# Another division of transposes, lookahead and bias in a linear-attention and quantized-FFN kernel

### Which function is being tuned?

```python
# layer 0: chunked linear attention, 16 heads of 64, chunks of 64 tokens
q, k, v = split(layernorm(x) @ W_qkv)
k = layernorm_per_head(k)
scores = where(causal, q_c @ k_c.T, 0)
y = S @ q_c + scores @ v_c ;  S = S + v_c.T @ k_c
x = x + layernorm(y @ W_o)
# layer 1: FFN with weights quantized to -1, 0, 1 and activations to 8 bits
wq, sw = round(w / mean(|w|)), ...        # one mean over all of w1, one over w2
h = layernorm(x) * gamma + beta
h = gelu((act_quant(h) @ w1q.T) / (sx * sw1) + b1)
x = x + layernorm((act_quant(h) @ w2q.T) / (sx2 * sw2) + b2)
```

### Which lines change?

- Q is computed with features on partitions, for two tiles at once, every second iteration (64 matmuls of 256 columns). ScalarE copies it from PSUM to `qf`; no DMA transpose of Q.
- K is turned by 8 TensorE transposes of 128x128 into PSUM and copied out by ScalarE; no DMA transpose of K. Quantized pieces are still turned by DMA, through 3 buffers where there were 4.
- The first norm runs 3 tiles ahead where it was 2, with 4 buffers of `h1f` (2 before) and 5 of `xs` (4 before).
- In the FFN stage ScalarE writes `b1` times a per-token scale into PSUM, and the matmuls add to it; the matmul of four rows and the splitting of `b1` into two bfloat16 parts go.
- A third of the absolute sums moves from ScalarE to VectorE; the centring of `wo` moves from GpSimd to VectorE; at the start the K weights are loaded ahead of the V and Q weights.
- PSUM slots are numbered anew: Q now stands behind V, so that an output projection is followed by K and then by the scores.

```diff
-            for s in slabs:
-                n = nF(t, s)
-                PE.wait_ge(s_fr[n % 3], before(n))
-                for h in range(2):
-                    b = 2 * s + h
-                    g = b % 4
-                    PE.matmul(half(n, h), lhsT=xf[32 * g:32 * g + 4, 8, :],
...
+                PE.wait_ge(s_seed, 4 * t + s + 1)
...
+        def proj_q(u):
+            for g in range(2):
+                n = nQ(u, g)
+                PE.wait_ge(s_fr[n % 3], before(n))
+                for m in range(4):
+                    f0 = (4 * g + m) * 128
+                    for kk in range(8):
+                        mi = PE.matmul(pair(n)[:, m * 256:(m + 1) * 256]
+                                       .rearrange("p (a n) -> p a n", a=2),
+                                       lhsT=wq[:, kk, f0:f0 + 128],
+                                       rhs=h1f[:, u % 4:u % 4 + 2, kk, :],
+                                       start=(kk == 0), stop=(kk == 7),
+                                       skip_group_check=True)
+                mi.then_inc(s_Q, 1)
+
+        def turn_k(u):
+            PE.wait_ge(s_fr[nK(u) % 3], emptied(nK(u)))
+            if turn_no["K", u] > 0:
+                PE.wait_ge(s_tout, turn_no["K", u])
+            for j in range(8):
+                mi = PE.transpose(PT[:, j * 128:(j + 1) * 128],
+                                  kt[:, u % 2, j * 128:(j + 1) * 128], ident[:])
+            mi.then_inc(s_turn, 1)
...
             if u < T:
                 PE.wait_ge(s_h1tp[u % 2], 16 * (u // 2 + 1))
-                proj(u, nK(u), 1024, s_K)
...
+                proj(u, nK(u), wk, s_K)
...
-                proj(u, nQ(u), 0, s_Q)
...
             if t >= 0:
-                PE.wait_ge(s_ktp[t % 2], 16 * (t // 2 + 1))
-                PE.wait_ge(s_qtp[t % 2], 16 * (t // 2 + 1))
+                PE.wait_ge(s_tout, turn_no["K", t] + 1)
+                for g in range(2):
+                    PE.wait_ge(s_fr[nQ(t, g) % 3], emptied(nQ(t, g)))
                 scores(t, 0)
                 scores(t, 1)
...
             if u < T:
-                proj(u, nV(u), 2048, s_V, (1,))
...
+                proj(u, nV(u), wv, s_V, (1,))
+                if u % 2 == 0:
+                    if u == 0:
+                        PE.wait_ge(s_qld, 16)
+                    PE.wait_ge(s_h1tp[1], 16 * (u // 2 + 1))
+                    proj_q(u)
+                turn_k(u)
+            if t >= 0:
+                out_proj(t)
...
+        def q_out(u, g):
+            n = nQ(u, g)
+            A.wait_ge(s_Q, u + g + 1)
+            A.copy(out=qf[:, :, 4 * g:4 * g + 4, :],
+                   in_=pair(n)[:].rearrange("p (m a n) -> p a m n", m=4, a=2)
+                   ).then_inc(s_fr[n % 3], 2)
...
+        def seed(t, s):
+            n = nF(t, s)
+            if t == 0 and s == 0:
+                A.wait_ge(s_b1, 16)
+            A.wait_ge(s_xq1, t + 1)
+            A.wait_ge(s_fr[n % 3], before(n))
+            A.activation(out=pair(n)[:], in_=b1b[:, s * 1024:(s + 1) * 1024],
+                         func=AF.Identity, scale=c1(ss1, t % 2)).then_inc(s_seed, 1)
...
+        def piece_sum_v(p):
+            q = place[p]
+            buf, s_ld = piece_buf(q)
+            V.wait_ge(s_ld, piece_landed(q))
+            V.tensor_reduce(out=c1((acc1, acc2)[p[1]], p[2]), in_=buf, axis=AX.X, op=ALU.add,
+                            apply_absolute_value=True).then_inc(s_absv, 1)
...
-            t, u, f = i, i + 1, i + 2
+            t, u, f = i, i + 1, i + 3
...
-                SP.dma_start_transpose(out=kf[:, u % 2], in_=kt[:, u % 2]
-                                       ).then_inc(s_ktp[u % 2], 16)
...
-                SP.dma_start_transpose(out=qf[:, u % 2], in_=qt[:]).then_inc(s_qtp[u % 2], 16)
```

More of the change, by code:

```diff
@@ L19 @@
 NWP = 32
+NX = 5
 def build(NT=4096):
@@ L64, in build @@
     O_SC = O_SBD + 2048
[L65 to L76, removed]
+    O_PC = O_SC + 4096
+    O_MASK = O_PC + 16384
+    O_IDENT = O_MASK + 256
+    O_ONES = O_IDENT + 256
+    O_ST = O_ONES + 512
+    assert O_ST + 1792 <= SB_BYTES
+    wq = at("wq", O_WQKV, [8, 1024], BF16)
+    wk = at("wk", O_WQKV + 16384, [8, 1024], BF16)
+    wv = at("wv", O_WQKV + 32768, [8, 1024], BF16)
     wo = at("wo", O_WO, [8, 1024], BF16)
@@ L150, in build, with nQ @@
     PM = PZ[:, 0:512]
+    PT = PM.bitcast(BF16)
     PSS = PZ[:, 512:1024]
+    slots = itertools.count()
+    slot = {}
+    for i in range(-1, T):
+        t, u = i, i + 1
+        for key in ([("K", u)] if u < T else [("F", 0, 0), ("F", 0, 1)]):
+            slot[key] = next(slots)
+        if t >= 0:
+            slot["SC", t, 0] = next(slots)
+            slot["SC", t, 1] = next(slots)
+        slot[("V", u) if u < T else ("F", 0, 2)] = next(slots)
+        if t >= 0:
+            slot["Y", t] = next(slots)
+        if u < T and u % 2 == 0:
+            slot["Q", u, 0] = next(slots)
+            slot["Q", u, 1] = next(slots)
+        if t >= 0:
+            slot["WO", t] = next(slots)
+    slot["F", 0, 3] = next(slots)
+    for t in range(1, T):
+        for j in range(4):
+            slot["F", t, j] = next(slots)
     def nK(t):
-        return 0 if t == 0 else 3 + 7 * (t - 1)
-    def nQ(t):
-        return 1 if t == 0 else 3 + 7 * (t - 1) + 1
+        return slot["K", t]
+    def nQ(t, g):
+        return slot["Q", t - t % 2, g]
     def nV(t):
-        return 2 if t == 0 else 3 + 7 * (t - 1) + 4
+        return slot["V", t]
     def nSC(t, g):
-        return 3 + 7 * t + 2 + g
+        return slot["SC", t, g]
     def nY(t):
-        return 3 + 7 * t + 5
+        return slot["Y", t]
     def nWO(t):
-        return 3 + 7 * t + 6
+        return slot["WO", t]
     def nF(t, s):
-        if t == 0:
-            return 3 + 7 * (T - 1) + (0, 1, 4, 7)[s]
-        return 3 + 7 * T + 1 + 4 * (t - 1) + s
+        return slot["F", t, s]
     def pair(n):
@@ L193, in before @@
         return 2 * (n // 3) - 1 + h
-    s_xld = [sem(f"x_loaded{i}") for i in range(4)]
-    s_xst = [sem(f"x1_stored{i}") for i in range(4)]
-    s_ost = [sem(f"out_stored{i}") for i in range(4)]
+    s_xld = [sem(f"x_loaded{i}") for i in range(NX)]
+    s_xst = [sem(f"x1_stored{i}") for i in range(NX)]
+    s_ost = [sem(f"out_stored{i}") for i in range(NX)]
     s_kld = [sem(f"wk_loaded{i}") for i in range(8)]
@@ L209, in build @@
     s_h1tp = [sem(f"h1_transposed{i}") for i in range(2)]
-    s_ktp = [sem(f"k_transposed{i}") for i in range(2)]
-    s_qtp = [sem(f"q_transposed{i}") for i in range(2)]
+    s_wtp = [sem(f"piece_transposed{i}") for i in range(3)]
+    s_turn, s_tout = sem("pe_turned"), sem("turned_out")
     s_K, s_Q, s_V = sem("pe_k"), sem("pe_q"), sem("pe_v")
@@ L246, in build, with quants @@
     place = {p: q for q, p in enumerate(pieces)}
-    nsum = [sum(1 for p in pieces[:q] if p[0] == "sum") for q in range(len(pieces))]
+    by_vector = {p for row in plan for j, p in enumerate(x for x in row if x[0] == "sum")
+                 if j % 3 == 2}
+    nsum = [sum(1 for p in pieces[:q] if p[0] == "sum" and (p in by_vector) == (r in by_vector))
+            for q, r in enumerate(pieces)]
     nqua = [sum(1 for p in pieces[:q] if p[0] == "quant") for q in range(len(pieces))]
+    def quants(t):
+        return [p for p in plan[t] if p[0] == "quant"] if 0 <= t < T else []
+    turns = []
+    for i in range(-1, T):
+        if i + 1 < T:
+            turns.append(("K", i + 1))
+        turns += [("mean", k) for k in range(2) if i == last_sum[k] + 1]
+    turn_no = {key: e for e, key in enumerate(turns)}
     early = 3 * NWP
@@ L279, in proj, with mean @@
                 for kk in range(8):
-                    if u == 0 and c0 == 1024 and h == 0:
+                    if u == 0 and w is wk and h == 0:
                         PE.wait_ge(s_kc, kk + 1)
                     mi = PE.matmul(half(n, h), lhsT=hf[:, kk, :],
-                                   rhs=wqkv[:, kk, c0 + h * 512:c0 + (h + 1) * 512],
+                                   rhs=w[:, kk, h * 512:(h + 1) * 512],
                                    start=(kk == 0), stop=(kk == 7))
                 mi.then_inc(sem_done, 1)
+        def proj_q(u):
[20 more added lines that the diff above has]
+            mi.then_inc(s_turn, 1)
+        def mean(k):
+            PE.wait_ge(s_tot, k + 1)
+            PE.wait_ge(s_tout, turn_no["mean", k])
+            PE.matmul(PM[:, 0:1], lhsT=ones[:], rhs=c1(tot, k), start=True, stop=True,
+                      skip_group_check=True).then_inc(s_turn, 1)
         def scores(t, g):
@@ L413, in pe_program @@
             if u < T:
-                proj(u, nV(u), 2048, s_V, (1,))
+                proj(u, nV(u), wv, s_V, (1,))
[5 more added lines that the diff above has]
+                turn_k(u)
+            if t >= 0:
+                out_proj(t)
             for k in range(2):
                 if t == last_sum[k] + 1:
[L417 to L421, removed]
+                    mean(k)
         ffn1(0, [3])
@@ L505, in quant_piece @@
```

(152 more changed lines are left out.)

220 lines of the change are left out of this document (89 added, 131 removed).

### What did one profiled run look like?

One profiled execution on the slowest core, in us unless ns is written; L12 is line 12 of the kernel. 1 busy time (PEld: TensorE's weight loads), 2 busy tenths in 40 slices (PEclk: granted clock), 3 DMA queues, 4 the chain that ended last, 5 costly groups with the idle time before them and its releaser, 6 DMA issues.

```text
span 1659.4 us, 24788 instructions; the slowest of 8 cores (1617.2 to 1659.4 us)
## 1 busy us (share of the span) xinstructions
PE 1463.2 (88%) x8180; PEld 666.0 (40%) x8180; DVE 1100.9 (66%) x1836; ACT 637.7 (38%) x1009; POOL 295.3 (18%) x218
## 2 busy tenths in 40 slices
PE   0566878748999988879999999999999999999997
PEld 0232434324544444333444444444444444444443
DVE  6222536525788877557877777676768777777764
ACT  0445866525755544332323232323223232323231
POOL 1251105333566766200000000000000000000000
PEclk9877989878999999989999999999999999999999
DMA  9778999999999999923342524343343434253332
GB/s 216 178 200 241 251 190 209 192 153 224 237 236 234 240 212 173 190 59 84 76 99 59 116 59 102 72 96 80 80 94 78 97 60 114 58 107 68 89 73 64
DMA packets 351581, 226.61 MB, mean 137 GB/s; under 512 B 314200, under 2 KB 314200, under 8 KB 351456
## 3 DMA queue, kind: packets, MB, share of 16 engines
q1 hardware_dynamic: 329360, 147.95, 46.1%
q0 software_dynamic: 22096, 77.08, 18.1%
HBM read 119.03 MB, written 33.55 MB: 92 GB/s over the span
## 4 chain that ended last, share of the span: by engine, by line
PE 68%; DMA 15%; ACT 4%; SPq 3%; issue 3%; DVE 3%; DVEq 2%; POOL 2%; ACTq 1%; POOLq 0%
PE pz L376 27%; PE pp L364 27%; PE pp L282 10%; DMA h1f<-h1t 6%; DMA xs<-x 3%; DMA x1s<-xs 3%; PE pp L340 2%; PE pp L355 1%; SPq L909 1%; DMA qf<-qt 1%; ACT pc L792 1%; DVEq L443 1%; SPq L937 1%; DMA pc<-w 1%; POOL wo L995 1%
## 5 line engine op out<-in xcount | busy, mean ns | idle before, releaser
L282 PE MATMUL pp<-wqkv,h1f 128*128 128x512 bf16 x1536 | 372.8, 399 | 140.8 <-DMA h1f<-h1t 117.0
L364 PE MATMUL pp<-w1p,xq1f 128*128 128x512 fp8e4 x2048 | 459.3, 383 | 0.0
L376 PE MATMUL pz<-w2p,xq2f 128*128 128x512 fp8e4 x2048 | 447.1, 379 | 0.0
L376 PEld LDWEIGHTS pz<-w2p,xq2f 128*128 128x128 bf16 x2048 | 200.4, 98 | 241.6
L364 PEld LDWEIGHTS pp<-w1p,xq1f 128*128 128x128 bf16 x2048 | 196.4, 99 | 245.8 <-issue 23.0
L282 PEld LDWEIGHTS pp<-wqkv,h1f 128*128 128x128 bf16 x1536 | 150.4, 102 | 332.9 <-issue 179.5
L569 DVE TENSOR_REDUCE st<-gsb 128x1 f32<-128x1024 f32 x128 | 152.5, 1213 | 130.6 <-ACT gsb L800 130.2
L806 ACT ACT_TABLE_LOAD x31 | 39.8, 1283 | 469.5 <-DVE st L608 469.5
L1006 POOL TENSOR_SCALAR lt<-pc,st 128x1024 bf16<-128x1024 f32 x64 | 182.9, 2857 | 191.4 <-DVE wqtp L500 118.9
L800 ACT ACTIVATE gsb<-pp,st 128x1024 f32<-128x1024 f32 x128 | 142.2, 1111 | 106.2 <-PE pp L364 100.3
L340 PE MATMUL pp<-wo,yf 128*128 128x512 bf16 x512 | 118.2, 385 | 14.4 <-ACT yf L777 14.4
(11 more groups left out here) (98 smaller groups left out, 1181.6 us busy)
## 6 DMA issues: line engine op xcount, KB each, us to landing
pc<-w POOLq DMA_DIRECT2D x128, 512.0 KB, 8.9
xs<-x SPq DMA_DIRECT2D x32, 512.0 KB, 5.7
x1s<-xs SPq DMA_DIRECT2D x32, 512.0 KB, 6.4
xs<-x1s SPq DMA_DIRECT2D x32, 512.0 KB, 3.8
out<-xs SPq DMA_DIRECT2D x32, 512.0 KB, 3.0
kst<-w_qkv SPq DMA_DIRECT2D x8, 512.0 KB, 18.4
wqkv<-w_qkv POOLq DMA_DIRECT2D x2, 2048.0 KB, 38.7
wost<-w_o POOLq DMA_DIRECT2D x8, 512.0 KB, 19.2
```

Of the source, the lines that this page charges most:

```text
L282: mi = PE.matmul(half(n, h), lhsT=hf[:, kk, :], rhs=wqkv[:, kk, c0 + h * 512:c0 + (h + 1) * 512], start=(kk == 0), stop=(kk == 7))
L364: mi = PE.matmul(half(n, h), lhsT=xf[:, kk, :], rhs=w1q[:, kk % 4, c0:c0 + 512, kk // 4], start=False, stop=(kk == 7), skip_group_check=True)
L376: mi = PE.matmul(PZ[:, h * 512:(h + 1) * 512], lhsT=xq2f[:, t % 2, kk, :], rhs=w2q[:, kk % 16, h * 512:(h + 1) * 512, kk // 16], start=(kk ...
```

### What were the times without the change?

| what | before |
|---|---|
| time, median of 3 runs (lowest to highest) | 1674.75 us (1669.78 to 1679.47) |
| profiled execution, slowest core (core 5): span, the only time listed for it | 1659.4 us |
| spans of the 8 cores | 1617.2 to 1659.4 us |
| PE busy | 1463.2 us, 88% of the span |
| VectorE, ScalarE, GpSimd busy | 1100.9, 637.7, 295.3 us |
| DMA engines' share, 160 to 250 us / 800 to 1200 us | 0.98 / 0.38 |
| PE busy in 350 to 450 / 450 to 560 / 800 to 1200 us | 80.13 / 106.32 / 400.00 us |

### What was predicted before the run?

TensorE was taken to bound both stages, in attention stopping mainly for DMA transposes. Terms: -106 - 15 - 27 + 14 + 55 = -79 us, about 1595 us; predicted 1593 us, range 1540 to 1645.

### Did it help?

New time over old: 0.9624, so faster.

| | before | after |
|---|---|---|
| time, median (lowest to highest, 4 runs each) | 1674.01 us (1669.78 to 1679.47) | 1612.46 us (1605.38 to 1613.12) |
| ratio, 95% interval | | 0.9624 (0.9589 to 0.9659) |
| span of the profiled execution; over the 8 cores | 1659.4; 1617.2 to 1659.4 us | 1611.1; 1595.8 to 1611.1 us |
| PE busy | 1463.2 us | 1460.6 us |
| first matmul, slowest core | 47.2 us | 29.9 us |

What follows compares the result with a forecast made beforehand.

Steps and rivals of the forecast that it cites:

- 27 and 15 us: FFN loses its bias matmuls, 27 us of a full engine; new order of loads saves some 15 us at the start.
- The waits for transposes, -106 us: Attention stage: TensorE's 70 us of waits for normed x behind the start and both Q waits vanish, 106 us.
- The new wait, +55 us: Output projection to attend step: VectorE needs 7 to 8.5 us, TensorE has 5.85; stop 1 to 2.5 us a tile, some 55.
- The terms at nothing: Attention stage: transfers of quantized pieces, still dense, may keep another few us; the sum gave them no number.
- K's transposes on TensorE, +14 us: Attention stage: eight transposes of K cost as much as the attend step's eight matmuls, 0.45 us a tile, 14 us in all.
- 7 to 8.5 us against 5.85: Output projection to attend step: VectorE's residual add, statistics and two masks, against TensorE's work left with Q behind V.

### Why was the prediction right, and which term was too small?

The measured 1612.5 us lie in the forecast 1540 to 1645 us, near the 1593 named as likeliest. In part that is luck: of the 37 us that the attention stage was to gain, the profiled slowest core gained 3.1, and 13 of the measured 61.6 us are in no trace.

- **The main cause of the gain.** On the profiled slowest core 45.5 of 48.3 us come from outside the attention stage: 28.2 us from the FFN without its bias matmuls (931.4 to 903.2 us) and 17.3 us from an earlier first matmul (47.2 to 29.9 us). The bias part put into the kernel before by itself shortened the FFN by the same 28.0 us (931.2 to 903.2 us, both with plain copies for transposes). The prediction had 27 and 15 us: right. Which part of the change gave the earlier start was not tried by itself.
- **The waits for transposes, -106 us: right in what went, but it was given back.** All 106 us of waits for normed x behind the start and for Q are gone. With every transpose of the kernel before replaced by a plain copy its attention stage fell from 671.6 to 592.0 us, so the transposes did hold it. With the transposes so relieved and still only two tiles of lookahead, 48 of the 70 us of waits for normed x went (69.8 to 21.5 us); at most the other 21.5 us can be the third tile's. Two against three tiles was not tried with the transposes themselves.
- **The new wait, +55 us: right in mechanism and size.** The prediction said that with Q behind V too little matmul work is left between an output projection and the attend step for VectorE's residual add and masks, so that TensorE stops for 1 to 2.5 us a tile. TensorE waited 48.9 us for the masks, in 26 stops, mostly of 1.7 us, about as often in iterations with a Q for two tiles (14) as in those without (12). With plain copies for all transposes these waits were as long (49.9 us), and there putting Q back between K and the scores, one tile at a time, cut them to 2.2 us, the attention stage from 657.3 to 606.4 us and the time from 1593.9 to 1545.3 us. So the place of Q, together with the PSUM slot numbers and the order of weight loads that go with it, is the cause of this loss. That run undid the pairing of two tiles as well; the stops, alike in both kinds of iteration, do not point to the pairing. The kernel with Q put back was not run with DMA transposes. Moving the masks ahead in VectorE's order won only 9.0 us: the waits went from the masks to the residual add and to V.
- **The terms at nothing: the step that was too small.** "The transfers of pieces may keep another few us" stood in no sum, and neither did any matmul time beside K's transposes. TensorE waited 22.7 us more for the residual add, and 16.3 of them came right behind VectorE's own waits for loads of x (56.6 us from 110 to 640 us); what made these loads late is not shown. And TensorE was busy for 26.2 us more of the stage (538.35, then 564.51 us), where K's transposes are 14.4. V's matmuls took 22.3 us more than K's, which are as many and as large, but that is no such term: all three projections took 372.8 us before and 377.8 us after.
- **K's transposes on TensorE, +14 us: right as matmul time.** Eight take 0.45 us from the first to the next instruction. With plain copies, K moved by such a copy instead left the time where it was (1597.3 against 1593.9 us, on two chips), as TensorE then stood for 7.6 and 12.0 us behind late loads of x; so what the transposes cost in the end stays open. The Trainium skill ("TensorE: Matmul & The Clock Gate", Part 4: PE-mode transpose) gives about 275 ns for one in a kernel and says that a copy out of PSUM must follow. The trace has less, 220 ns on average for one, and shows the copy, 1.02 us on ScalarE; in a row the eight overlap, to 56 ns each.
- **The sum for the attention stage.** On the profiled slowest core 106.2 us of waits went and 71.6 us came (48.9 + 22.7), the other waits behind the first matmul went from 19.0 us (for Y and the masks) to 23.2 us (for weights), and matmuls took 26.2 us more: -4 us, where -3.1 was measured and -37 (-106 + 14 + 55) forecast. With 17.3 us at the start and 28.2 us in the FFN this makes the 48.3 us of that core. The other 13 us of the measured 61.6 were in no term and are not explained by a trace. What the traces do show is that the change takes most of the spread out of the cores: before they ended the attention stage between 676.6 and 718.8 us, after between 685.0 and 698.4 us, while on the median core the stage became 17 us longer.

### What carries over to other kernels?

When two projections change places, count for each engine what it must do between two points of the loop and what matmul work is left there: here that count, 7 to 8.5 us against 5.85, gave a stop of 1 to 2.5 us a tile before any run, and most stops were 1.7 us long. When a wait is put down to the last step of a chain, follow the chain further: moving that step ahead can only rename the wait, and a wait for one engine can be that engine's wait for a load. A DMA transpose that nobody waits for still holds its queue (72.7 us for K's here) for what stands behind it; and a term that vanishes from one core's waits is worth only what the slowest core keeps of it.

### What did the runs show of the hardware that was not expected?

- A DMA transpose of 256 KB held its issuing queue for 1.2 us at least and for up to 12.8 us (in the kernel before, 110 to 640 us: K 1217 ns least, 1751 median, 11814 most; normed x 12776 most). Plain copies of the same size held it for 0.7 us on average in that kernel (19.4 us for 29 copies of normed x).
- The Trainium skill ("DMA: Bandwidth & Descriptors", Latency and other measured facts) states 261 GB/s for a DMA transpose whose middle dimension is not contiguous and some 350 to 400 GB/s where it is, by which an estimate for 256 KB is 0.7 to 1 us. Landing took 3.1 us at best after an issue, and 7.0 us in the median for K in the kernel before, so that the rate alone does not give it; what the rest is made of was not told apart.
- The eight bias matmuls of a tile, with only 4 rows each, were worth 0.88 us a tile (28.2 / 32): as much as four full matmuls of 512 columns (3.45 us for 16).
